# Ten multiplications of a zero tile ahead of the second batch's transposes

### What is the reference?

```python
x = _attn(h, context, Wq2, Wk2, Wv2, Wo2, bo2) + x     # 16 heads of 64
h = _ln(x, g3, be3)
y = h @ Wp + bp                                        # 128 -> 1024
a, gate = (y[..., :FF_HID], y[..., FF_HID:])           # FF_HID = 512
x = a * gelu(gate, approximate=False) @ W2 + b2 + x
```

### Which lines change?

Between the third hidden block of the first batch and the second batch's transposes, TensorE now waits until the second batch's input is complete and then multiplies the zero tile ten times. The wait stands there because VectorE reads `psO` until then.

```diff
         WARM = (9, 4, 2, 4)
+        LATE_WARM = 10
         EARLY = 2
@@
             ff_hidden(0, 1)
             ff_hidden(0, 2)
+            pe.wait_ge(ff.sum_rdy, 2)
+            keep_warm(LATE_WARM)
             ff_transpose(1)
             ff_hidden(0, 3)
```

### Where does the old version spend its time?

One profiled execution on the slowest core, in us unless ns is written; L12 is line 12 of the kernel. 1 busy time (PEld: TensorE's weight loads), 2 busy tenths in 40 slices (PEclk: granted clock), 3 DMA queues, 4 the chain that ended last, 5 costly groups with the idle time before them and its releaser, 6 DMA issues.

```text
span 528.8 us, 7804 instructions; the slowest of 8 cores (519.9 to 528.8 us)
## 1 busy us (share of the span) xinstructions
PE 507.3 (96%) x2722; PEld 402.8 (76%) x2722; DVE 390.1 (74%) x696; ACT 316.3 (60%) x461; POOL 157.0 (30%) x236
## 2 busy tenths in 40 slices
PE   5689999999999999999999999999999999999987
PEld 5478888877777877877787787878778787877766
DVE  4356788888897878768787877879887687878353
ACT  2055566666467566656656665665766566566662
POOL 4354676884380032230302204112011101001010
PEclk8679999999999999999999999999999999999998
DMA  7970000401000000000000000000000000000000
GB/s 173 147 113 1 2 0 1 96 1 61 0 2 1 0 1 0 2 1 1 0 1 0 2 0 2 0 1 0 2 0 1 0 2 0 1 1 1 0 1 20
DMA packets 9714, 8.46 MB, mean 16 GB/s; under 512 B 5772, under 2 KB 8844, under 8 KB 9548
## 3 DMA queue, kind: packets, MB, share of 16 engines
q1 hardware_dynamic: 9244, 7.70, 8.1%
q10 hardware_dynamic: 432, 0.27, 0.3%
HBM read 7.71 MB, written 0.26 MB: 15 GB/s over the span
## 4 chain that ended last, share of the span: by engine, by line
PE 89%; DMA 4%; issue 3%; DVE 2%; SPq 1%; ACT 1%; POOL 0%; POOLq 0%; DVEq 0%; ACTq 0%
PE psO L482 9%; PE psS L384 9%; PE psO L489 9%; PE psO L484 9%; PE psB L449 5%; PE psB L447 5%; PE psB L446 5%; PE psA L449 5%; PE psA L446 4%; PE psA L447 4%; DMA raw_b<-in_wkT 4%; PE psA L406 4%; PE psB L512 3%; PE psM L512 2%; PE psO L464 2%
## 5 line engine op out<-in xcount | busy, mean ns | idle before, releaser
L935 DVE TENSOR_REDUCE mx<-psS 128x1 f32<-128x402 f32 x256 | 137.8, 570 | 45.9 <-PE psS L384 45.6
L975 DVE TENSOR_TENSOR PL<-Pf,PH 128x1024 fp32r<-128x1024 f32 (+1 forms) x124 | 149.9, 1209 | 19.9 <-ACT PH L797 18.4
L1369 POOL TENSOR_TENSOR xacc<-osum,xacc 128x256 f32<-128x256 f32 x30 | 29.8, 994 | 282.0 <-ACT osum L783 161.4
L795 ACT ACTIVATE Pf<-psB 128x1024 f32<-128x1024 f32 (+1 forms) x56 | 54.0, 964 | 54.9 <-PE psB L449 54.6
L482 PE MATMUL psO<-PH,cvH 128*97 128x512 f32 (+1 forms) x208 | 85.8, 412 | 0.5 <-ACT osb L804 0.5
L795 ACT ACTIVATE Pf<-psA 128x1024 f32<-128x1024 f32 (+1 forms) x56 | 54.0, 965 | 51.8 <-PE psA L449 51.6
L484 PE MATMUL psO<-PH,cvL 128*96 128x512 f32 (+1 forms) x208 | 81.7, 393 | 0.0
L384 PE MATMUL psS<-cTH,qH 96*128 96x402 f32 x256 | 74.8, 351 | 0.7 <-issue 0.6
L489 PE MATMUL psO<-PL,cvH 128*97 128x512 f32 (+1 forms) x208 | 66.5, 395 | 0.0
L384 PEld LDWEIGHTS psS<-cTH,qH 96*128 96x128 f32 x256 | 48.0, 189 | 15.9 <-DVE mx L935 1.9
L797 ACT ACTIVATE PH<-psA 128x1024 fp32r<-128x1024 f32 (+1 forms) x56 | 53.6, 957 | 0.0
(11 more groups left out here) (170 smaller groups left out, 900.9 us busy)
## 6 DMA issues: line engine op xcount, KB each, us to landing
cT_in<-in_ctxT SPq DMA_DIRECT2D x2, 600.4 KB
c_in<-in_ctxN SPq DMA_DIRECT2D x2, 576.0 KB
wv_sb<-in_wv SPq DMA_DIRECT2D x1, 512.0 KB, 10.7
wvo<-in_wo SPq DMA_DIRECT2D x1, 512.0 KB, 15.5
raw_b<-in_wqT SPq DMA_DIRECT2D x1, 512.0 KB, 14.0
raw_a<-in_wo SPq DMA_DIRECT2D x1, 512.0 KB, 11.9
wqk<-in_wp SPq DMA_DIRECT2D x1, 512.0 KB, 3.7
wqk<-in_wq SPq DMA_DIRECT2D x1, 384.0 KB, 6.9
```

The costliest lines, as they stand in the source:

```text
L795: nc.scalar.activation(Pf[b][0:rows, 0:w], src, ACT.Exp).then_inc(f.exp_done, 1)
L935: nc.vector.tensor_reduce(mx[:, f.chunks[c][0], i:i + 1], psS[:, c % 2 * BANK:c % 2 * BANK + SW], AX.X, ALU.max).then_inc(f.s_used, 1)
L975: nc.vector.tensor_tensor(PL[b][0:rows, 0:w], Pf[b][0:rows, 0:w], f32(PH[b][0:rows, 0:w]), ALU.subtract).then_inc(f.pl_rdy, 1)
L1369: nc.gpsimd.tensor_tensor(xacc[par][:, :, :], osum[hh][:, :, :], xacc[par][:, :, :], ALU.add).then_inc(f.add_done, 1)
```

### How fast was the old version?

| | |
|---|---|
| time, median of 3 runs | 529.04 us (528.97 to 530.84) |
| profiled execution, slowest core (core 4) | span 528.8 us |
| spans of the 8 cores in it | 519.9 to 528.8 us |
| TensorE busy (core 4) | 507.3 us, 96% |
| VectorE, ScalarE, GpSimd busy | 74%, 60%, 30% |
| mean granted TensorE clock, core 4 | 0.977 of full |
| share of the chain that ended last | TensorE 89%, DMA 4%, issue 3%, VectorE 2% |

### What happened to the run time?

New time over old: 0.9956, so close to no change.

| | before | after |
|---|---|---|
| time, median of 11 runs each | 529.31 us | 526.76 us |
| ratio, 95% interval | | 0.9956 (0.9937 to 0.9974) |
| spans of the 8 cores, profiled execution | 519.9 to 528.8 us | 520.3 to 524.1 us |
| TensorE, last product of cross-attention to last addition, mean of 8 cores | 15.01 us | 13.71 us |
| the same, lowest and highest core | 13.71 and 15.89 us | 13.70 and 13.72 us |

The two lower rows are worked out from the timelines of all cores: end of the last addition on VectorE less the start of the last `wvo,osb` matmuls. The ratio puts the gain at 2.3 us, with 1.4 to 3.3 us as its interval. Runs whose time a slower state of the chip had lengthened are left out of the ratio; they are in the median.

A forecast was written before the change was run, and what follows sets the result against it. The prediction took the tail to be held up by TensorE starving, then running hidden blocks partly at half clock. Those blocks taking 3.0 us in place of 4.64 gain 1.6 us, giving 527.5 us, range 526.7 to 529.2 us.

The forecast's parts named there:

- The gap lowers the clock, and the products prevent it: Tail, second batch: TensorE idles 3.03 us, then hidden blocks average 0.63 clock, about 3.4 us at half; zero products fill the idle time.
- The products are free: Before the second batch's transposes: twenty records take about 2.2 us, ending about 515.8 us, before the normalised input at 516.29 us.
- The short idle pieces that remain leave the clock full: Around the zero products: two or three idle pieces of half a microsecond remain and were expected to leave the clock full.
- The hidden blocks take 3.0 in place of 4.64 us, so the gain is 1.6 us: Tail's hidden blocks: 24 matmuls at 0.117 us plus 0.2 for the start take 3.0 us, not 4.64; gain 1.6 us.
- Within half a per cent: Whole kernel: gain of 0.3%, below the 0.5% bound; chance 0.90 within 0.5%, 0.05 faster and 0.05 slower by more.
- The two ways to a smaller gain or a loss: Tail: clock falls during the products, delaying transposes 1.4 us (530.4 us), or falls later (529.0 us); no separate chances given.

### Why was the prediction right?

The main cause, stated outright: ahead of the second batch's transposes TensorE was idle for 3.0 us, and behind that gap seven of eight cores ran their feed-forward blocks partly at half clock (1.2 in place of 2.4 GHz). Ten zero products fill the gap, and the granted clock stays at full. The tail (here from the last product of cross-attention to the last addition) then takes 13.70 to 13.72 us on all eight cores in two profiled executions, where it took 15.01 us on average and up to 15.89 us before. The kernel went from 529.31 to 526.76 us, ratio 0.9956 (0.9937 to 0.9974), and from 529.76 to 527.50 us, ratio 0.9975 (0.9954 to 0.9996), in a second comparison. In that one the granted clock, averaged over the whole kernel, all cores and the runs that the ratio uses, rose from 0.9835 to 0.9882, so the clock came back not only in the profiled executions.

The forecast was 527.5 us, from 526.7 to 529.2 us, and it was reached by the mechanism that it named. Its size fits the second comparison better than the first, whose 526.76 us lies only just inside the range. That it does is in part luck: the 2.3 us of the first comparison are more than the 1.3 to 1.5 us that the traces account for, and nothing on record explains the rest.

- **The gap lowers the clock, and the products prevent it.** Right. With the new wait kept and the products left out, seven cores lost their clock again, the tail took 15.15 us on average, the granted clock was 0.9834, and the kernel was no faster than before (ratio 1.002, 0.9998 to 1.0042). So it is the products and not the changed order of waits.
- **The products are free.** Right, with little to spare. They were put at 2.2 us from the rate of the output layer's records, and fill 2.50 us of the 2.82 us between the last addition into the second batch's input and its normalised form. The rate was right, 0.11 us a record; what the sum left out is a fixed part of about 0.27 us for the whole group (five, ten and twenty products filled 1.38, 2.50 and 4.73 us). The transposes still start 0.05 to 0.06 us after their input. With twenty products the transposes started 1.80 us after their input, the tail took 15.40 us at full clock, and the ratio was 0.9993 (0.9978 to 1.0008): the gain was spent on the products.
- **The short idle pieces that remain leave the clock full.** Right for ten products (0.19, 0.32 and 0.40 us idle): no fall in sixteen core records. But it was an assumption, with no row behind it. With five products (0.19, 1.43 and 0.40 us idle) six of eight cores still fell in the profiled execution, on core 0 with 4.46 us of hidden blocks at a clock of 0.62. Over eight runs the granted clock was 0.9861, between the 0.9835 of before and the 0.9882 of ten products, and the mean of the spans fell by 1.05 us (1.37 us with ten). So five products prevent part of the falls.
- **The hidden blocks take 3.0 in place of 4.64 us, so the gain is 1.6 us.** The size of the blocks is right: 2.93 us at full clock, and ScalarE and VectorE kept up with that pace. The 4.64 us were read off the chain up to 522.52 us; from start to start it was 4.48 us, so the gain on that core is 1.5 us. What the step left out is that the loss differs by core. In the profiled execution before, it was 0 us on core 0, 1.54 us on core 4 and 2.18 us on core 6, and the metric takes the slowest core of each execution. The measured gains, 2.3 us (1.4 to 3.3) and 1.3 us (0.2 to 2.4), both hold 1.5 us.
- **Within half a per cent.** Right by the ratios, 0.44% and 0.25%, though the first interval reaches 0.63%. Half a per cent is 2.6 us, more than the 2.18 us that the most affected core lost in the trace, so this stretch alone was unlikely to pass it.
- **The two ways to a smaller gain or a loss.** One was that the clock falls already during the zero products, so that they end after the normalised input is there (530.4 us); the other, that it falls later all the same (529.0 us). Neither came: the ten products took 2.50 us on every core of both profiles, and the hidden blocks behind them 2.92 to 2.94 us, all at full clock.

That the same program loses its clock on one core and keeps it on the next fits what the Trainium skill says in "TensorE: Matmul & The Clock Gate", Part 1 (The HAM clock gate): the monitor that sets the clock watches in a free-running rhythm that a kernel's start does not reset. By that rule it is chance where a gap falls in the rhythm, and the traces agree as far as they go, though no run here tests it: core 0 kept full clock through the same 3.00 us gap behind which core 6 had half clock from its first transpose. The same part states that the gate has two states, half and full, and the clock records of all 16 core traces, before and after, hold no level but 0.50 and 1.00 (a value between, such as the 0.62 above, is the average of a window over both).

### What carries over to other kernels?

Where TensorE starves for a few microseconds on the path and then has dense work to do, look at the granted clock behind the gap, on every core, since a single core may have been spared. If it falls, filler that starts as early as its operands allow and ends just before the awaited input cost nothing here. Measure how long one product takes in the record, because too few leave part of the fall (five here) and too many spend the gain (twenty here). Judge such a change by the stretch concerned on all cores: 1.3 us was plain there, and barely outside the noise in the time of the whole. But one profiled execution can mislead where the loss differs from run to run, as it did with five products, so look at the granted clock of many runs as well.

### What was unexpected of the hardware?

- A gap of 1.43 us, with 0.19 and 0.40 us on its sides and 1.38 us of products before it, still cost six of eight cores their clock in the profiled execution.
- The fall can come late: on core 4 of the kernel before, the clock was full for the whole gap and for the six hidden matmuls behind the transposes, and fell only in the second batch's blocks, while core 6 had it down as its transposes began.
- Products of zero tiles keep the clock: sixteen of sixteen core records with ten of them, and eight of eight with twenty, stayed at full clock through the transposes and the hidden blocks.
- The clock can fall without a long wait ahead of it. On core 0 of the first profile with ten products it was 0.66 on average from 130 to 135 us, far from the changed place, while TensorE was busy for 4.84 us of the five before and 4.94 us of these five; its longest wait from 120 to 130 us was 0.25 us. The full clock found above is that of the tail alone; why it fell there is open.
